# Cross-attention scores from three products of split words in place of one float32 product

## The chip, the cores and the metric

One core of a Trainium2 chip runs the whole program. The metric is the device time of one execution in microseconds (us); lower is better. The engines are called as the profile calls them: PE (matrix products), PEld (PE's weight loads), DVE (vector), ACT (scalar), POOL (GpSimd) and SP (it only issues DMAs here).

## What is computed

A two-layer perceiver block on x of shape (2, 32, 512), with a context of shape (2, 512, 512). The first layer has a quantised mix with the context, self-attention and a mixture of experts. The second has the cross-attention that the change touches, then an attention over heads and a feed-forward part. Cut to the cross-attention:

```python
q = (layernorm(x) @ Wq.T)      # 32 heads of 128, RMS-normed per head, times q_norm_w
k = (ctx @ Wk.T)               # 8 KV heads of 128, RMS-normed per head, times k_norm_w
v = (ctx @ Wv.T)
scores = einsum('bhqd,bhkd->bhqk', q, repeat(k, 4)) / sqrt(128) + mask
out = einsum('bhqk,bhkd->bhqd', softmax(scores), repeat(v, 4))
x = x + concat_heads(out) @ Wo.T
```

## The kernel before

Every engine has its own instruction list, written by hand, and the lists meet only at semaphores. The order on an engine is the order in which the code issues; there is no scheduler.

**K and V.** The context's K and V are made in 32 units of 128 context rows by 512 columns (`fill`, line 334 for the products). A unit is 12 products: four chunks of the inner dimension, each as three products of "split words". Both operands have been split ahead into a high word (a copy in the type float32r, which PE takes in one pass) and a low word (the rest), and high*high + high*low + low*high stands for the float32 product. Units 0 to 7 and 24 to 31 give V, units 8 to 23 give K, which is normalised and transposed into `kT`. The units are spread between the steps of the first layer as filling for PE; the table `FILL` says how many quarter units stand where. The last 54 quarter-chunk products ("rest") run without a break, and one unit ("last") stands behind the first score product.

**The scores and what follows.** There are 16 score units k (8 KV heads g by 2 batches b). Four query heads share a KV head, so a unit is q (128 dims by 4 heads x 32 rows, in `qTx`) against K (128 dims by 512 context rows, in `kT`): one float32 product of 128x128 by 512, line 578. Such a product shows as two records on PE. A PE step k then has the transposes of the softmax of unit k-2 (line 588), the product with V of unit k-3 (line 597), and for every second unit from k=6 on the output projection of one KV head (`out_heads`, line 566). The three score banks are `SBANKS`. Around it, for each unit: DVE takes the row maximum (line 919), ACT the exponential (line 1156), DVE the reciprocal and the scaling (lines 926 and 927), PE transposes, ACT copies the transposed tile to SBUF (line 1165, `ptb`), PE multiplies with V, DVE copies the result out (line 911).

**Order on ACT.** In its step u ACT has the exponential of unit u, then (in u=0) the copy of the last V unit (line 1044), then the copy of the transposed tile of unit u-2.

**POOL.** It raises small tiles to the power -1/2 for the norms (lines 1193, 1197, 1212). From the last K unit to the next layer norm it has nothing to do.

Of the kernel before, what the change touches and what calls it, by code (L numbers as in the profile page):

```python
# [16 lines left out]
F32 = mybir.dt.float32  # L17
F32R = mybir.dt.float32r
BF16 = mybir.dt.bfloat16
ALU = mybir.AluOpType  # L20
ACT = mybir.ActivationFunctionType
AX_X = mybir.AxisListType.X

P = 128
B, S, D = 2, 32, 512
# [7 lines left out]
H, KVH, HD = 32, 8, 128  # L33
# [11 lines left out]
C_N = 450  # L45

FB_EB, FB_SB, FB_SB3, FB_N = 0, 2048, 2304, 2816
# [17 lines left out]
KUNITS = 16  # L65
# [19 lines left out]
silu_in silu_done h_ready hT_psum hT_ready  # L85
qsq_done qms_ready rq_ready qn_ready qnT_psum qTx_ready
kv_unit_done kraw_ready kms_ready kms_eps rk_ready kn_ready kT_psum kT_ready v_ready
sx_done pmax_ready pexp_done pn_ready ptx_psum ptx_ready ox_done otx_ready
lq_done lk_done lv_done lqk_sb lv_sb vg_ready vg2_ones vg2_ready qd_psum kd_psum qd_ready kd_ready ls_done ls_shift le_done
at_ready lo_done lo_ready of_psum of_ready ly_done  # L90
xa_done ge_in ge_done xm_ready xmT_psum xmT_ready f_done fin_ready
# [3 lines left out]
def build(nc, x_d, cst_d, fb_d, rw_d, ctx_d, kv_d, items_d, mask_d, late_d, l1w_d, out_d):  # L95
    with ExitStack() as ctx:
        def sb(name, shape, dt=F32):
            return ctx.enter_context(nc.sbuf_tensor(name, shape, dt))
# [9 lines left out]
        lastw = sb("lastw", [P, 8, SLOT])  # L108
        kT = sb("kT", [P, KVH, B, CTX])
        V = sb("V", [P, 2, TILES, 512])  # L110
        r1 = sb("r1", [P, FB_N])
        r2 = sb("r2", [P, 3072])
        x = sb("x", [T, D])
        xn = sb("xn", [T, D])
        xT = sb("xT", [P, KC, T])
        cst = sb("cst", [P, C_N])
        ksq = sb("ksq", [P, 512])
        kn = sb("kn", [P, 3, 512])
        nmask = kn[:, 2, :]
# [18 lines left out]
        PIECES += [(("c", 1), 512 * c, 512) for c in range(4)]  # L138
        PIECES += [(("w", p), 0, SLOT) for p in (1, 2, 3)]
        ACT_SPLIT_AFTER = {2: (8, 9, 10, 11), 4: (12,), TILES: (13,), 2 * TILES: (14,)}  # L140
        DVE_SPLIT_AFTER = {6: (12,), TILES: (13,), 2 * TILES: (14,)}
        l1w = [lastw[:, i, :].rearrange("p (k n) -> p k n", k=KC) for i in range(5)]
        otx = lastw[:, 5, :].rearrange("p (h t) -> p h t", t=T)
# [33 lines left out]
        of = lastw[:, 5, 0:256].rearrange("p (i t) -> p i t", i=4)  # L177

        xm, xmT = lastw[0:T, 5, 256:320], lastw[0:T, 5, 320:384]

        SBANKS = (6, 0, 1)
        QPARTS = [(n, 8 * j, 8 * j + 8) for j, n in enumerate((3, 4, 5, 6))]
# [24 lines left out]
        def bank(n):  # L207
            return ps[:, n, :]
# [101 lines left out]
        def _(pe):  # L310
# [242 lines left out]


            NU = KVH * B
            pe.wait_ge(s["kT_ready"], KUNITS)
            pe.wait_ge(s["qTx_ready"], 8)

            def out_heads(g):
                i = I_XO + g  # L560
                item(i)
# [8 lines left out]

            for k in range(NU + 3):
                if k < NU:
                    g, b = k // B, k % B
                    if k >= 3:
                        pe.wait_ge(s["pmax_ready"], k - 2)
                    elif k:
                        pe.wait_ge(s["v_ready"], KUNITS - 2 + k)
                    pe.matmul(bank(SBANKS[k % 3]), qTx[:, g, b, :], kT[:, g, b, :],  # L578
                              start=True, stop=True).then_inc(s["sx_done"], 1)
                    if k == 0:  # L580
                        fill("last")
                u = k - 2
                if 0 <= u < NU:
                    pe.wait_ge(s["pn_ready"], u + 1)
                    if u >= 2:
                        pe.wait_ge(s["ptx_ready"], u - 1)
                    for j in range(4):
                        mm = pe.transpose(ps[:, (2, 5)[u % 2], P * j:P * j + P], pb[u % 3][:, P * j:P * j + P], ident)  # L588
                    mm.then_inc(s["ptx_psum"], 1)
                u = k - 3  # L590
                if 0 <= u < NU:
                    g, b = u // B, u % B
                    pe.wait_ge(s["ptx_ready"], u + 1)
                    if u >= 2:
                        pe.wait_ge(s["otx_ready"], u - 1)
                    for j in range(4):
                        mm = pe.matmul(ps[:, 3 + u % 2, 0:P], V[:, g // 4, 4 * b + j, HD * (g % 4):HD * (g % 4) + HD],  # L597
                                       ptb[u % 2][:, P * j:P * j + P], start=(j == 0), stop=(j == 3))
                    mm.then_inc(s["ox_done"], 1)
                if u >= 3 and u % 2 == 1:  # L600
                    out_heads(u // 2 - 1)
# [409 lines left out]

        @block.scalar
        def _(act):
            def evac(name):
                n0, n1 = FILL_TO[name]
                for n in range(n0, n1):
                    u = n // 4
                    ki = turned(n)
                    if ki is not None:
                        act.wait_ge(s["kT_psum"], ki + 1)  # L1020
                        g, b, c = 4 * (ki // TILES), ki % TILES // 4, ki % 4
                        act.activation(kT[:, g:g + 4, b, P * c:P * c + P],  # L1022
                                       bank(2).rearrange("p (g n) -> p g n", g=4), ACT.Copy).then_inc(s["kT_ready"], 1)
                    if n % 4 != 3:
                        continue
                    act.wait_ge(s["kv_unit_done"], u + 1)
                    k = key_of(u)
                    if k is not None:
                        if k >= 3:
                            act.wait_ge(s["kT_psum"], k - 2)  # L1030
                        act.activation(kn[:, k % 3, :], bank(u % 2), ACT.Copy).then_inc(s["kraw_ready"], 1)  # L1031
                        act.wait_ge(s["kraw_ready"], k + 1)
                        if k >= 2:
                            act.wait_ge(s["rk_ready"], k - 1)
                        if k:
                            act.wait_ge(s["kms_ready"], k)
                        for g in range(4):
                            head = slice(HD * g, HD * g + HD)
                            ins = act.activation(ksq[:, head], kn[:, k % 3, head], ACT.Square,  # L1039
                                                 scale=float(HD ** -0.5), accum_out=kms[k % 2][:, g:g + 1])  # L1040
                        ins.then_inc(s["kms_ready"], 1)
                    else:
                        v = value_of(u)
                        act.activation(V[:, v // TILES, v % TILES, :], bank(u % 2), ACT.Copy)\  # L1044
                           .then_inc(s["v_ready"], 1)
                    for i in ACT_SPLIT_AFTER.get(u, ()):
                        split(i)

            def split(i):

                key, lo, n = PIECES[i]
                act.wait_ge(s[f"raw_in{i}"], 16)
                if key[0] == "w" and key[1] >= 2:
                    act.wait_ge(s["kv_unit_done"], TILES * (key[1] - 1))
                act.activation(hi_lo[key][0][:, lo:lo + n], raw[key][:, lo:lo + n], ACT.Copy)\
                   .then_inc(s["high_done"], 1)
# [96 lines left out]
            for u in range(NU + 2):  # L1153
                if u < NU:
                    act.wait_ge(s["pmax_ready"], u + 1)
                    act.activation(pb[u % 3], pb[u % 3], ACT.Exp, bias=pmx[:, u:u + 1], scale=-1.0,  # L1156
                                   accum_out=psm[:, u:u + 1]).then_inc(s["pexp_done"], 1)
                if u == 0:
                    evac("last")
                if u >= 2:  # L1160
                    v = u - 2
                    act.wait_ge(s["ptx_psum"], v + 1)
                    if v >= 2:
                        act.wait_ge(s["ox_done"], v - 1)
                    act.activation(ptb[v % 2], bank((2, 5)[v % 2]), ACT.Copy).then_inc(s["ptx_ready"], 1)  # L1165

            copy_xT(4)
            copy_qk(lambda out, src: act.activation(out, src, ACT.Copy), act, 0)
# [14 lines left out]
        def _(pool):  # L1183
            def evac(name):
                for u in ended(*FILL_TO[name]):
                    k = key_of(u)
                    if k is not None:
                        pool.wait_ge(s["kms_ready"], k + 1)
                        pool.tensor_scalar(kms[k % 2], kms[k % 2], LN_EPS, None, ALU.add).then_inc(s["kms_eps"], 1)  # L1189
                        pool.wait_ge(s["kms_eps"], k + 1)  # L1190
                        if k >= 2:
                            pool.wait_ge(s["kn_ready"], k - 1)
                        pool.tensor_tensor(rk[k % 2], kms[k % 2], nhalf, ALU.pow).then_inc(s["rk_ready"], 1)  # L1193

            def rsqrt_var(n):
                pool.wait_ge(s["var_ready"], n + 1)
                pool.tensor_tensor(rstd, ve, nhalf[0:T, 0:1], ALU.pow).then_inc(s["rstd_ready"], 1)  # L1197
# [15 lines left out]
            evac("q0")  # L1213
            evac("rest")
            evac("last")
            rsqrt_var(4)
            pool.memset(vg2[:, DK, :], 1.0).then_inc(s["vg2_ones"], 1)
            pool.wait_ge(s["vg2_ones"], 1)
# [90 lines left out]
```

## Time and profile before

| | us |
|---|---|
| median of three executions (lowest, highest) | 262.77 (261.64, 268.03) |
| the profiled execution, whole time | 262.14 |
| its span in the trace | 260.3 |
| last run of K/V products without a break | 155.99 to 168.26 |
| first score product to the end of the cross-attention's products | 168.26 to 223.76 |
| the rest, with the attention over heads and the feed-forward part | 223.76 to 260.3 |

The whole time is 1.84 us more than the span, so a change of the span is read as the same change of the time. The profiled execution was 0.63 us below the median. The granted clock of PE is given as a share of its 2.4 GHz, and was 0.984 over the span.

### The profile page before, as it was taken

The page shows a single profiled execution, that of the slowest core. Times are in us where ns is not written, and L with a number is a line of the kernel's source. Part 1 is how long each engine was busy: PE and PEld are TensorE (multiplying, and loading weights), DVE is VectorE, ACT ScalarE, POOL GpSimd, SP SyncE. Part 2 cuts the span into 40 slices and gives each one's busy share as a digit, 9 for nine tenths or more (in the row PEclk, how much of TensorE's full clock was granted, in tenths as well). Part 3 has the DMA queues.
Part 4 walks back from the last instruction along what each step waited for, and adds up shares of the span by engine and source line. Part 5 has one row for each costly group of instructions (what it writes and reads, how often), then busy time and mean ns, then how long its engine had stood idle before and what let it go on. Part 6 is the DMA issues. An engine that isn't in the chain of part 4 may idle for free.

```text
span 260.3 us, 4551 instructions
## 1 busy us (share of the span) xinstructions
PE 246.0 (94%) x1811; PEld 164.7 (63%) x1811; DVE 112.4 (43%) x319; ACT 107.4 (41%) x289; POOL 31.1 (12%) x52
## 2 busy tenths in 40 slices
PE   8989999999998999599999999999999999998794
PEld 2667798877352658133788888757666667465451
DVE  2788743662851404423423210046444451347253
ACT  4688103837241144513597732246444341004000
POOL 1000000243010012113133310000000000110010
PEclk9999999999999999889999999999999999999898
DMA  5999939639599999089940001049974100000000
GB/s 177 350 409 420 416 96 353 263 116 423 210 332 423 427 418 423 37 292 389 420 193 0 0 4 40 3 145 423 431 291 157 68 3 0 3 1 3 5 0 20
DMA packets 9093, 53.25 MB, mean 205 GB/s; under 512 B 1200, under 2 KB 1456, under 8 KB 3184
## 3 DMA queue, kind: packets, MB, share of 16 engines
q1 hardware_dynamic: 9072, 52.97, 52.1%
q8 instruction: 14, 0.23, 0.4%
q14 instruction: 7, 0.06, 0.1%
HBM read 52.83 MB, written 0.13 MB: 203 GB/s over the span
## 4 chain that ended last, share of the span: by engine, by line
PE 82%; DMA 6%; DVE 4%; ACT 4%; issue 1%; SPq 1%; POOL 0%; DVEq 0%; ACTq 0%; POOLq 0%
PE ps L334 30%; PE ps L545 6%; PE ps L597 6%; PE ps L566 6%; PE ps L578 5%; PE ps L365 5%; PE ps L458 3%; DMA ring<-in_items 3%; PE ps L404 3%; PE ps L508 3%; PE ps L588 3%; DMA kT<-in_kv 3%; PE ps L343 3%; PE ps L349 2%; PE ps L621 1%
## 5 line engine op out<-in xcount | busy, mean ns | idle before, releaser
L334 PE MATMUL ps<-wsp,cts 128*128 128x512 f32 x384 | 95.5, 399 | 0.6 <-DVE wsp L708 0.6
L334 PEld LDWEIGHTS ps<-wsp,cts 128*128 128x128 f32 x384 | 70.1, 188 | 18.0 <-issue 2.5
L919 DVE CUSTOM_DVE_ANT_0 r<-ps,kn 128x512 f32<-128x512 f32 x16 | 11.1, 691 | 32.0 <-PE ps L578 32.0
L698 DVE TENSOR_SCALAR kn<-kn,sc 128x128 f32<-128x128 f32 x64 | 13.9, 281 | 22.2 <-POOL sc L1193 22.2
L1156 ACT ACTIVATE r<-r,sc 128x512 f32<-128x512 f32 x16 | 11.6, 726 | 24.2 <-DVE sc L919 24.2
L1039 ACT ACTIVATE ksq<-kn 128x128 f32<-128x128 f32 x64 | 19.1, 299 | 0.5
L545 PE MATMUL ps<-ring,xT 128*64 128x512 f32 x64 | 16.1, 655 | 3.0 <-ACT xT L1060 3.0
L1197 POOL TENSOR_TENSOR sc<-sc 64x1 f32<-64x1 f32 x6 | 3.7, 608 | 124.3 <-DVE sc L727 91.1
L1044 ACT ACTIVATE V<-ps 128x512 f32<-128x512 f32 x16 | 9.6, 597 | 19.9 <-PE ps L334 19.8
L597 PE MATMUL ps<-r,V 128*128 128x128 f32 x128 | 17.0, 277 | 0.1
L1193 POOL TENSOR_TENSOR sc<-sc 128x4 f32<-128x4 f32 x16 | 16.7, 1043 | 1.3
L578 PE MATMUL ps<-kT,r 128*128 128x512 f32 x32 | 16.8, 612 | 0.0
L597 PEld LDWEIGHTS ps<-r,V 128*128 128x128 f32 x128 | 15.5, 192 | 0.5 <-ACT r L1165 0.5
L458 PE MATMUL ps<-ring,xT 128*64 128x512 f32 x64 | 14.8, 598 | 0.8 <-DMA ring<-in_items 0.8
L566 PE MATMUL ps<-ring,lastw 128*64 128x256 f32 x128 | 15.4, 385 | 0.0
L1031 ACT ACTIVATE kn<-ps 128x512 f32<-128x512 f32 x16 | 9.5, 595 | 9.3 <-PE ps L334 9.2
L588 PEld LDWEIGHTS ps<-cst,r 128*128 128x128 f32 x64 | 7.8, 141 | 8.8 <-issue 5.3
L1022 ACT ACTIVATE kT<-ps 128x512 f32<-128x512 f32 x16 | 9.4, 588 | 8.9 <-PE ps L343 8.9
L1189 POOL TENSOR_SCALAR sc<-sc 128x4 f32<-128x4 f32 x16 | 4.0, 247 | 71.6 <-ACT ksq L1039 70.7
L545 PEld LDWEIGHTS ps<-ring,xT 128*64 128x64 f32 x64 | 4.7, 148 | 12.2 <-issue 9.1
L1039 ACT ACTIVATION_READ_ACCUMULATOR ksq<-kn 128x1 f32 x64 | 12.0, 188 | 0.0
L566 PEld LDWEIGHTS ps<-ring,lastw 128*64 128x64 f32 x128 | 8.6, 136 | 4.5
(197 smaller groups left out, 302.3 us busy)
## 6 DMA issues: line engine op xcount, KB each, us to landing
ring<-in_items SPq DMA_DIRECT2D x34, 1024.0 KB, 9.2
lastw<-in_l1w SPq DMA_DIRECT2D x5, 1024.0 KB, 8.9
kT<-in_kv SPq DMA_DIRECT2D x12, 256.0 KB, 5.9
V<-in_ctx SPq DMA_DIRECT2D x2, 1024.0 KB, 9.7
kT<-in_kv SPq DMA_DIRECT2D x2, 1024.0 KB, 9.9
lastw<-in_late SPq DMA_DIRECT2D x1, 1416.0 KB, 15.5
r<-in_fb SPq DMA_DIRECT2D x1, 1408.0 KB, 6.0
V<-in_kv SPq DMA_DIRECT2D x1, 1024.0 KB, 10.1
```

The lines of the kernel that those rows point to most:

```text
L334: mm = pe.matmul(bank(u % 2), a, w, start=(kc == 0 and q == 0), stop=(kc == KC - 1 and q == 2))
L365: mm = pe.matmul(halves(n)[h], lhs[:, kc, :], w[:, kc, 256 * h:256 * h + 256], start=(start and kc == 0), stop=(stop and kc == KC - 1), sk ...
L458: mm = pe.matmul(ps[T * h:T * h + T, n, :], xT[:, 2 * a + k, :], w[:, k, h, :], start=(a == 0 and k == 0), stop=(a == 1 and k == 1))
L545: mm = pe.matmul(ps[T * h:T * h + T, (3, 4, 6, 7)[m], :], xT[:, 2 * a + k, :], w[:, k, h, :], start=(a == 0 and k == 0), stop=(a == 1 and ...
L566: mm = pe.matmul(halves(7)[h], otx[:, GH * g + j, :], w[:, j, 256 * h:256 * h + 256], start=(g == 0 and j == 0), stop=(g == KVH - 1 and j ...
L578: pe.matmul(bank(SBANKS[k % 3]), qTx[:, g, b, :], kT[:, g, b, :], start=True, stop=True).then_inc(s["sx_done"], 1)
L588: mm = pe.transpose(ps[:, (2, 5)[u % 2], P * j:P * j + P], pb[u % 3][:, P * j:P * j + P], ident)
L597: mm = pe.matmul(ps[:, 3 + u % 2, 0:P], V[:, g // 4, 4 * b + j, HD * (g % 4):HD * (g % 4) + HD], ptb[u % 2][:, P * j:P * j + P], start=(j ...
L698: ins = dve.tensor_scalar(cols, cols, rk[v % 2][:, g:g + 1], None, ALU.mult)
L1039: ins = act.activation(ksq[:, head], kn[:, k % 3, head], ACT.Square, scale=float(HD ** -0.5), accum_out=kms[k % 2][:, g:g + 1])
L1156: act.activation(pb[u % 3], pb[u % 3], ACT.Exp, bias=pmx[:, u:u + 1], scale=-1.0, accum_out=psm[:, u:u + 1]).then_inc(s["pexp_done"], 1)
L1193: pool.tensor_tensor(rk[k % 2], kms[k % 2], nhalf, ALU.pow).then_inc(s["rk_ready"], 1)
```

## The change

The score product is made as the K/V products are, from split words:

- ACT gets a function `high(u)`: two copies to float32r, of K (128x512, to `khi`) and of q (128x128, to `qhi`), for unit u. From u=2 on it waits for the score product of unit u-2, since the buffers alternate. Units 0 and 1 are made behind the V copies of K/V units 27 and 28 (`HIGH_FROM`), unit u+2 at the end of ACT's step u.
- POOL gets two subtractions per unit, raw minus high, of the same shapes (to `klo` and `qlo`). It waits for both high words of the unit.
- PE's score product becomes three products 128x128 by 512, and PE waits for all four split tiles of the unit (`sh_ready`, `sl_ready`) ahead of them, in place of one wait for all of `kT` and `qTx` ahead of the loop.
- The split tiles lie over memory that is free at that time (`spl`, over parts of `r1`, `xT`, `ksq` and `kn`). No DMA is added or moved.

```diff
@@ names of the split tiles
+        khi, klo = [spl[:, 7 + i, :] for i in range(2)], [spl[:, 4 + i, :] for i in range(2)]
+        qhi, qlo = [spl[:, 6, P * i:P * i + P] for i in range(2)], [spl[:, 6, P * i:P * i + P] for i in (2, 3)]
@@ tensor engine
-            pe.wait_ge(s["kT_ready"], KUNITS)
-            pe.wait_ge(s["qTx_ready"], 8)
...
-                    g, b = k // B, k % B
                     if k >= 3:
                         pe.wait_ge(s["pmax_ready"], k - 2)
                     elif k:
                         pe.wait_ge(s["v_ready"], KUNITS - 2 + k)
-                    pe.matmul(bank(SBANKS[k % 3]), qTx[:, g, b, :], kT[:, g, b, :],
-                              start=True, stop=True).then_inc(s["sx_done"], 1)
+                    pe.wait_ge(s["sh_ready"], 2 * k + 2)
+                    pe.wait_ge(s["sl_ready"], 2 * k + 2)
+                    for q, (a, w) in enumerate(((qhi, khi), (qhi, klo), (qlo, khi))):
+                        mm = pe.matmul(bank(SBANKS[k % 3]), a[k % 2], w[k % 2], start=(q == 0), stop=(q == 2))
+                    mm.then_inc(s["sx_done"], 1)
@@ scalar engine
+            def high(u):
+
+                if u >= 2:
+                    act.wait_ge(s["sx_done"], u - 1)
+                act.activation(khi[u % 2], kT[:, u // B, u % B, :], ACT.Copy).then_inc(s["sh_ready"], 1)
+                act.activation(qhi[u % 2], qTx[:, u // B, u % B, :], ACT.Copy).then_inc(s["sh_ready"], 1)
...
+                    if u == HIGH_FROM:
+                        act.wait_ge(s["kT_ready"], KUNITS)
+                        act.wait_ge(s["qTx_ready"], 8)
+                    if u in (HIGH_FROM, HIGH_FROM + 1):
+                        high(u - HIGH_FROM)
...
                     act.activation(ptb[v % 2], bank((2, 5)[v % 2]), ACT.Copy).then_inc(s["ptx_ready"], 1)
+                if u + 2 < NU:
+                    high(u + 2)
@@ gpsimd
+            for u in range(KVH * B):
+                pool.wait_ge(s["sh_ready"], 2 * u + 2)
+                pool.tensor_tensor(klo[u % 2], kT[:, u // B, u % B, :], khi[u % 2].bitcast(F32), ALU.subtract)\
+                    .then_inc(s["sl_ready"], 1)
+                pool.tensor_tensor(qlo[u % 2], qTx[:, u // B, u % B, :], qhi[u % 2].bitcast(F32), ALU.subtract)\
+                    .then_inc(s["sl_ready"], 1)
```

Where the instructions stand. ACT before, from the run of V copies (line 1044, which is line 1058 in the changed kernel) into the first exponentials (line 1156, later 1175) and copies of transposed tiles (line 1165, later 1184):

```order
93 L1044 ACTIVATE V<-ps 128x512 x5
94 L1156 ACTIVATE r,sc<-r,sc 128x512
95 L1044 ACTIVATE V<-ps 128x512
96 L1156 ACTIVATE r,sc<-r,sc 128x512 x2
97 L1165 ACTIVATE r<-ps 128x512
98 L1156 ACTIVATE r,sc<-r,sc 128x512
```

ACT in the changed kernel, the same stretch (lines 1025 and 1026 are the two copies of `high`):

```order
93 L1058 ACTIVATE V<-ps 128x512 x2
94 L1025 ACTIVATE spl<-kT 128x512
95 L1026 ACTIVATE spl<-r 128x128
96 L1058 ACTIVATE V<-ps 128x512
97 L1025 ACTIVATE spl<-kT 128x512
98 L1026 ACTIVATE spl<-r 128x128
99 L1058 ACTIVATE V<-ps 128x512 x2
100 L1175 ACTIVATE r,sc<-r,sc 128x512
101 L1058 ACTIVATE V<-ps 128x512
102 L1025 ACTIVATE spl<-kT 128x512
103 L1026 ACTIVATE spl<-r 128x128
104 L1175 ACTIVATE r,sc<-r,sc 128x512
```

The high words of units 0 and 1 stand ahead of the first exponential, those of unit 2 behind the copy of the last V unit.

PE before, from the last K/V products into the scores (line 578), with the transposes of line 588 and the V products of line 597:

```order
74 L334 MATMUL ps<-wsp,cts 128x512 x54
75 L578 MATMUL ps<-kT,r 128x512
76 L334 MATMUL ps<-wsp,cts 128x512 x12
77 L578 MATMUL ps<-kT,r 128x512 x2
78 L588 MATMUL ps<-cst,r 128x128 x4
79 L578 MATMUL ps<-kT,r 128x512
80 L588 MATMUL ps<-cst,r 128x128 x4
```

PE in the changed kernel (the scores are line 585, the K/V products line 342, the transposes line 595):

```order
74 L342 MATMUL ps<-wsp,cts 128x512 x54
75 L585 MATMUL ps<-spl 128x512 x3
76 L342 MATMUL ps<-wsp,cts 128x512 x12
77 L585 MATMUL ps<-spl 128x512 x6
78 L595 MATMUL ps<-cst,r 128x128 x4
79 L585 MATMUL ps<-spl 128x512 x3
80 L595 MATMUL ps<-cst,r 128x128 x4
```

Nothing has moved on PE; each score product has become three.

## Rows read from the trace of the kernel before

**Rows 1.** The page: PE's busy time, and the chain's shares by engine.

```profile
PE 246.0 (94%) x1811; PEld 164.7 (63%) x1811; DVE 112.4 (43%) x319; ACT 107.4 (41%) x289; POOL 31.1 (12%) x52
...
PE 82%; DMA 6%; DVE 4%; ACT 4%; issue 1%; SPq 1%; POOL 0%; DVEq 0%; ACTq 0%; POOLq 0%
```

**Rows 2.** Chain that ended last, 155 to 195: start us, us, what.

```profile
155.99 12.27 PE ps L334 x54
168.26 0.86 PE ps L578 x2
169.12 2.77 PE ps L334 x12
171.89 0.87 PE ps L578 x2
...
174.14 0.66 PE ps L588 x4
174.79 0.86 PE ps L578 x2
...
181.62 0.86 PE ps L578 x2
182.48 0.44 PE ps L588 x4
182.91 0.89 PE ps L597 x8
183.81 1.88 PE ps L566 x16
185.68 1.06 PE ps L578 x2
...
188.07 0.86 PE ps L578 x2
...
194.52 0.86 PE ps L578 x2
```

**Rows 3.** Timeline, ACT and DVE: start us, us, engine, line, tiles [idle before].

```profile
171.93 0.60 ACT L1044 ACTIVATE V<-ps 128x512 f32<-128x512 f32 x1 [1.07 <-PE ps L334]
...
182.51 0.69 DVE L919 CUSTOM_DVE_ANT_0 r<-ps,kn 128x512 f32<-128x512 f32 x1 [0.69 <-PE ps L578]
...
183.25 0.73 ACT L1156 ACTIVATE r<-r,sc 128x512 f32<-128x512 f32 x1 [0.89 <-DVE sc L919]
183.32 0.49 DVE L927 TENSOR_SCALAR r<-r,sc 128x512 f32<-128x512 f32 x1
...
183.97 0.58 ACT L1165 ACTIVATE r<-ps 128x512 f32<-128x512 f32 x1
```

**Rows 4.** ACT's copies to float32r and its 128x128 squares: ns min/median/max, forms.

```profile
L1055 ACT ACTIVATE cts<-kT x8: 617/626/636, 3.7 to 18.5; 128x512 fp32r<-128x512 f32 x8
...
L1039 ACT ACTIVATE ksq<-kn x64: 293/296/315, 46.8 to 149.4; 128x128 f32<-128x128 f32 x64
```

**Rows 5.** Groups of instructions on POOL: count, busy us, mean ns, idle before.

```profile
L1193 POOL TENSOR_TENSOR sc<-sc 128x4 f32<-128x4 f32 x16 | 16.7, 1043 | 1.3
...
L1222 POOL COPY kn<-kn 32x256 f32<-32x256 f32 x4 | 1.6, 394 | 6.5 <-DVE kn L949 6.3
...
L1298 POOL MEMSET const-float32-1.0<- 128x1 f32 x1 | 0.1, 100 | 0.0
```

**Rows 6.** Timeline, 49.5 to 53, a POOL instruction beside a DVE one.

```profile
49.97 2.29 DVE L708 TENSOR_TENSOR wsp<-kT,wsp 128x2048 fp32r<-128x2048 f32 x1 [2.16 <-ACT wsp L1055]
...
51.83 0.53 POOL L1189 TENSOR_SCALAR sc<-sc 128x4 f32<-128x4 f32 x1 [2.27 <-ACT ksq L1039]
...
55.23 0.23 POOL L1189 TENSOR_SCALAR sc<-sc 128x4 f32<-128x4 f32 x1 [1.67 <-ACT ksq L1039]
```

**Rows 7.** Stretches: width, busy PE PEld DVE ACT POOL, PEclk, DMA share, GB/s.

```profile
104.00:108.00 4.00, 1.00 (x9) 0.52 (x9) 1.25 (x5) 3.82 (x11) 1.29 (x3) 1.00 0.17 72
108.00:112.00 4.00, 4.00 (x12) 1.21 (x14) 1.91 (x1) 0.00 (x0) 0.00 (x0) 0.58 0.04 8
```

More of the change, by code:

```diff
@@ L87 @@
 kv_unit_done kraw_ready kms_ready kms_eps rk_ready kn_ready kT_psum kT_ready v_ready
-sx_done pmax_ready pexp_done pn_ready ptx_psum ptx_ready ox_done otx_ready
+sh_ready sl_ready sx_done pmax_ready pexp_done pn_ready ptx_psum ptx_ready ox_done otx_ready
 lq_done lk_done lv_done lqk_sb lv_sb vg_ready vg2_ones vg2_ready qd_psum kd_psum qd_ready kd_ready ls_done ls_shift le_done
@@ L110, in build @@
         V = sb("V", [P, 2, TILES, 512])
-        r1 = sb("r1", [P, FB_N])
         r2 = sb("r2", [P, 3072])
@@ L114, in build @@
         xn = sb("xn", [T, D])
+        cst = sb("cst", [P, C_N])
+        with nc.sbuf_tensor("spl", [P, 9, 512], F32R) as spl:
+            pass
+        r1 = sb("r1", [P, FB_N])
         xT = sb("xT", [P, KC, T])
-        cst = sb("cst", [P, C_N])
         ksq = sb("ksq", [P, 512])
@@ L140, in build @@
         ACT_SPLIT_AFTER = {2: (8, 9, 10, 11), 4: (12,), TILES: (13,), 2 * TILES: (14,)}
+        HIGH_FROM = 27
         DVE_SPLIT_AFTER = {6: (12,), TILES: (13,), 2 * TILES: (14,)}
```

## The prediction

> **What bounds the kernel now.** I read the page's head first: PE is busy 94% of the span, and 82% of the chain that ended last is PE's [rows 1]. So the first question is what PE's own work costs, and the second whether the new suppliers keep pace with it. The chain in the score stage [rows 2] is to be read as a list of PE's work with hardly a gap. A score takes 0.86 us, the transposes 0.44, the V product 0.89, an output projection 1.88. From score to score that is 2.19 us in a step without a projection, and from unit 6 on a pair of steps, one of them with a projection, is 188.07 to 194.52, 6.45 us. DVE and ACT wait for PE there (idle 0.69 and 0.89 us before their first instruction of a unit [rows 3]). That makes PE the bound, but it doesn't tell how long a way from one score to the next but one would be, and the change puts exactly such a way in.
>
> **Gain on PE.** The three products are of the K/V products' kind. 54 of those in a row took 12.27 us, 0.227 us each [rows 2]. Three make 0.68, and 12 behind a float32 product took 2.77 against 2.72 by that pace, so I take 0.69. A float32 score takes 0.86. Each unit saves 0.17 us; 16 units save 2.7 us at most.
>
> **Units 0 and 1.** ACT makes their high words behind the V copies of units 27 and 28, in a run in which it does one 0.60 us copy per 2.7 us of products, and POOL is idle. I cost them at nothing. Without that cover they would cost what unit 2 costs below.
>
> **Cost of a split.** ACT needs 0.62 for the 128x512 copy to float32r [rows 4], and 0.28 for the 128x128 one (estimate: the 0.296 us square of that shape, without its accumulator, rounded down). Together 0.90 us. POOL has no subtraction of this shape in the trace, so it is bounded. A copy of 256 columns took 0.394 us and a fill of one column 0.100 [rows 5]; the difference is 1.15 ns per column for one input. If a second input costs nothing, 512 columns take 0.69 and 128 take 0.25 us: with 0.05 between them p = 1.0 us for a unit. If the two inputs are read one behind the other, 2.3 ns per column, they take 1.28 and 0.39: p = 1.7 us. If every two-input instruction on POOL has in addition the 1.04 us that one on 4 columns takes [rows 5], less the 0.10 already counted, p = 3.6 us. I take 1.7: the one-input copy is the nearest row by kind, the 1.04 us row is a power, whose work per column is another. A gain is excluded, since POOL did nothing there before.
>
> The Trainium skill (GPSIMD Engine Reference, section 3.1) has 4497 ns for a two-input add of 2048 columns on this engine. As an estimate from that page, 512 columns would be 1.12 us and 128 would be 0.28, so p near 1.5, and the sum below would be 0.6 us less. No row here shows it.
>
> **Unit 2 is late.** ACT reaches its high words only behind the copy of the last V unit, which ends at 171.93 + 0.60 = 172.53 [rows 3]. Adding 0.90 for the copies, 0.08 to POOL, p = 1.70 and 0.05 to PE gives 175.26. Before, this score followed the one of unit 1 at 171.89 + 0.87 = 172.76 [rows 2]. That is 2.50 us lost.
>
> **The loop from score k to score k+2.** Behind a score come, in this order: 0.69 for the products, 0.06 to DVE, 0.74 from the start of the maximum to the start of the exponential (182.51 to 183.25), 0.72 to the start of ACT's tile copy (183.97), 0.58 for it [rows 3], 0.90 for the two high words, 0.08, p = 1.70, 0.05 back to PE, and 0.22 because the first weights of a PE that stood waiting are loaded in the open (four transposes behind a wait took 0.66, behind running work 0.44 [rows 2]). The loop is 5.74 us. What waits behind PE's new wait is all of its step: transposes, V product, projection. Behind the transposes in turn waits ACT's next tile copy, and behind the V product DVE's copy out.
>
> PE's own work for two steps without a projection is 2 x (0.69 + 0.44 + 0.89) = 4.04 us, less than the loop, so the loop sets the pace from score 2 to 4 and from 4 to 6: 11.48 us, where before it took 181.62 - 172.76 = 8.86. That is 2.62 lost, and 0.22 more for score 6's own open weight load. From unit 6 on a pair of steps has a projection, and PE needs 6.45 - 2 x 0.17 = 6.11 us against a loop of 5.74. There the supply is hidden, with 0.37 us to spare, and each of the ten scores 6 to 15 gains its 0.17.
>
> **The sum.** 2.50 + 2.62 + 0.22 - 10 x 0.17 = +3.6 us. Against the profiled execution's own 262.14 us that is 265.8 us. The median of the three runs is 0.63 us higher, which I leave inside the range. What comes behind the cross-attention only shifts. Its weights landed long before (DMAs for it are issued behind the last K/V unit, whose products aren't late).
>
> **Rivals.** (1) *POOL is quick.* With p = 1.0 each of the three latency-bound places (unit 2 and two loops) gets 0.7 shorter: 3.6 - 2.1 = +1.5, 263.6 us. Even at p = 0 it is 3.6 - 5.1 = -1.5, 260.6 us; ACT's part alone holds scores 2, 4 and 6 back. For it speaks that POOL's copy takes only 1.15 ns a column; against it, that two inputs are read. (2) *POOL becomes the bound, and the kernel is slower.* The loop overtakes PE's 6.11 us at p = 1.70 + 0.37 = 2.07. From there a microsecond of p costs 3 in the first part and 4.5 more in the pairs from 6 to 15. At p = 2.07 the sum is 3.6 + 1.1 = 4.7, and the 2% (5.25 us) that a measurement of this kernel can tell from no change is reached at p = 2.14. At the upper bound, p = 3.6: 3.6 + 3 x 1.9 + 4.5 x 1.53 = +16.2, 278 us. For it speaks the 1.04 us of every power on 4 columns, against it the 0.39 us copy.
>
> (3) *DVE and POOL keep each other out.* In the rows, POOL's small scalar instruction normally takes 0.23 us; started at 51.83 while DVE subtracted two tiles (49.97 to 52.26), it took 0.53 and ended as that subtraction had ended [rows 6]. In this stage the DVE instruction that stands out is the scaling, which takes 0.49 us for 512 columns where the maximum takes 0.69 [rows 3], once per unit. It comes just when POOL would start on a unit in the startup: the scaling of unit k follows the maximum of unit k+1, about 3.4 to 3.9 us behind score k, and POOL starts at 3.8. If it holds POOL for up to 0.49 us at the three latency-bound places, the sum is 3.6 + 1.5 = +5.1, 267.2 us; the other order, POOL first, delays only a scaling that PE asks for behind score k+2, and is free. From unit 6 on the 0.37 to spare takes most of it. By the Trainium skill (SBUF — State Buffer, "SBUF: two separate sides") the two share a port pair that goes to one of them for a whole instruction, if DVE runs in a two-port mode or reads two SBUF inputs; by that rule the change has this cost, and the row at 51.83 agrees.
>
> (4) *PE's clock falls.* PE would stand 2.5 us before score 2 and 1.7 (5.74 less 4.04) before scores 4 and 6. Where it had been busy only 1.00 of 4 us, the granted clock of the next 4 us was 0.58 of 2.4 GHz [rows 7], which gives away about 4 x (1 - 0.58) = 1.7 us of PE's work. Here it would still be busy over half of the time, which speaks against. With it: +5.3, 267.4 us.
>
> **How the numbers follow.** The forecast has 0.47, rival 1 0.14, rival 2 0.12, rival 3 0.15, rival 4 0.12. The range goes from 262.5 (p between 0.5 and 1.0) to 270.5 (both rivals 3 and 4 on top, or p near 2.3); only rival 2's upper part and the lowest corner of rival 1 are out, and these are under 2 in 10. Slower by over 2%, above 268.0 us, are rival 2 and the upper half of the cases 3 and 4 together with the median's offset: 0.22. Faster by over 2%, below 257.5, no case gives, since even the full gain on PE is 2.7 us: 0.02. The rest, 0.76, is within 2%.
>
> **What would show it.** Right: a POOL pair of 1.7 us per unit; PE idle about 2.5 us before score 2, released by POOL; scores 2, 4, 6 about 5.7 us apart; then pairs of 6.1 us without a wait for POOL; three score products at 0.23 us each. Rival 1: pairs of POOL near 1.0. Rival 2: PE waits for POOL at every second score to the end. Rival 3: POOL subtractions of two lengths, the long ones beside the scaling. Rival 4: a granted clock below 1.00 between 172 and 195. I am wrong if ACT's copies are held by something that I took for idle, if PE's products of mixed type cost more than 0.69 for three, or if a subtraction into float32r takes POOL another path than a copy.

## The result and the profile after

The changed kernel takes 265.85 us, median of 17 executions (263.43 to 274.5), the kernel before 262.67 (258.51 to 269.81, 17). The ratio is 1.0186, 95% interval 1.0143 to 1.023. Taken once more on another occasion it was 1.0079 (1.0042 to 1.0116). The two intervals don't overlap. Both say slower, neither shows 2% with its whole interval, and why they differ is not settled. Some executions have a granted clock near 0.95 over their span and are about 3% longer; they are in the medians and not in any ratio, and the profiles of two experiments below (high words first, low words on DVE) are of that kind, though the clock in their score stage was 1.00.

Whole times vary by several microseconds from run to run, so I use a measure that a trace gives: from the start of the first score product to the end of the last output projection. Before it is 223.76 - 168.26 = 55.50 us. The changed kernel has 227.26 - 167.48 = 59.78 in its first profile and 59.22 in its second, 4.3 and 3.7 more. In the first pair of profiles the whole time grew by only 1.65 us (262.14 to 263.79): the stage began 0.78 us earlier, and what comes behind it took 1.9 us less (see "The tail" below).

The changed kernel's page, the rows that answer to [rows 1]:

```profile
PE 242.4 (93%) x1827; PEld 168.1 (64%) x1827; DVE 119.7 (46%) x319; ACT 118.8 (45%) x321; POOL 59.5 (23%) x84
...
PE 78%; DMA 6%; ACT 5%; DVE 4%; POOL 2%; issue 1%; SPq 1%; DVEq 0%; ACTq 0%; POOLq 0%
```

PE has less work (246.0 before, 242.4 now), and its share of the chain falls, while POOL enters the chain (0% before, 2% now). The chain that ended last in the changed kernel, which answers to [rows 2] (start us, us, what; the scores are line 585, the projections line 571):

```profile
167.48 0.69 PE ps L585 x3
168.16 2.75 PE ps L342 x12
...
170.94 0.60 ACT V L1058
171.54 0.52 ACT spl L1025
172.06 0.20 ACT spl L1026
...
172.33 1.27 POOL spl L1239
173.60 0.61 POOL spl L1241
...
174.34 1.52 PE ps L585 x3
...
175.88 0.69 DVE r L926
...
180.73 0.93 PE ps L585 x3
...
182.99 0.70 PE ps L585 x3
...
186.54 0.93 PE ps L585 x3
...
192.90 0.70 PE ps L585 x3
...
199.02 0.70 PE ps L585 x3
```

The first half of the list is the way to score 2 as the prediction had it: V copy, two high words, two subtractions, products. Score 2 starts at 174.34, score 4 at 180.73, score 6 at 186.54: loops of 6.39 and 5.81 us. From score 8 to score 10 it is PE's own 6.12 us. Ahead of score 6 the profile's chain (in the part left out) names ACT's copies for unit 7, which ended at 186.47. The work that score 6 needed is POOL's small subtraction of unit 6: it ended at 185.75 + 0.65 = 186.40, and PE began 0.14 us later, as it did behind POOL ahead of scores 2 and 4. So all three waits are for POOL.

The groups on POOL and DVE in the changed kernel (ns min/median/max, first and last start):

```profile
L1239 POOL TENSOR_TENSOR spl<-kT,spl x16: 1267/1279/1289, 160.7 to 212.8; 128x512 fp32r<-128x512 f32 x16
...
L1241 POOL TENSOR_TENSOR spl<-r,spl x16: 453/464/651, 162.0 to 214.0; 128x128 fp32r<-128x128 f32 x16
...
L934 DVE TENSOR_SCALAR r<-r,sc x16: 486/488/1552, 172.4 to 217.9; 128x512 f32<-128x512 f32 x16
```

The large subtraction takes 1.28 us, as the prediction's bound had it in which both inputs are paid for. The small one takes 0.46, and in the chain 0.61. The scaling on DVE (line 934, before line 927 with 0.49 us each time) now takes up to 1.55 us.

The granted clock in the changed kernel (columns as in [rows 7]; PEclk is the third number from the end):

```profile
172.00:176.00 4.00, 1.66 (x5) 1.31 (x6) 1.96 (x5) 1.79 (x6) 3.51 (x4) 0.81 0.91 356
176.00:180.00 4.00, 3.32 (x19) 2.73 (x17) 3.09 (x8) 3.27 (x9) 1.28 (x2) 0.77 1.01 426
```

PE stood 2.75 us ahead of score 2 and was busy 1.66 us of the first of these stretches. Read in steps of 1 us, the clock was 1.00 until 174, then 0.73, 0.50, 0.50 and 0.56, and 1.00 again from 178; 0.50 is the level of 1.2 GHz. Score 2's products lie in that stretch and took 1.52 us, where those of scores 4 and 6, at 1.00, took 0.93.

### The profile page after: what moved, and what is told of

Its sections match the earlier page's. It is cut to its first block, busy times and chain, and to the rows that moved or that the text cites. A ratio compares the mean times of both kernels' runs of the same rounds, so it can differ in the third digit from the quotient of the medians.

```text
span 261.9 us, 4663 instructions
## 1 busy us (share of the span) xinstructions
PE 242.4 (93%) x1827; PEld 168.1 (64%) x1827; DVE 119.7 (46%) x319; ACT 118.8 (45%) x321; POOL 59.5 (23%) x84
## 4 chain that ended last, share of the span: by engine, by line
PE 78%; DMA 6%; ACT 5%; DVE 4%; POOL 2%; issue 1%; SPq 1%; DVEq 0%; ACTq 0%; POOLq 0%
PE ps L342 30%; PE ps L571 6%; PE ps L466 5%; PE ps L604 5%; PE ps L585 5%; PE ps L373 4%; DMA ring<-in_items 3%; DMA kT<-in_kv 3%; PE ps L412 3%; PE ps L553 3%; PE ps L516 3%; PE ps L351 3%; PE ps L595 2%; PE ps L357 2%; PE ps L628 1%
## 5 line engine op out<-in xcount | busy, mean ns | idle before, releaser
L1239 POOL TENSOR_TENSOR spl<-kT,spl 128x512 fp32r<-128x512 f32 x16 | 20.5, 1279 | 35.9 <-ACT spl L1026 35.5
L585 PE MATMUL ps<-spl 128*128 128x512 f32 x48 | 16.2, 449 | 5.7 <-POOL spl L1241 4.2
L553 PE MATMUL ps<-ring,xT 128*64 128x512 f32 x64 | 14.6, 598 | 3.7 <-ACT xT L1079 3.0
L934 DVE TENSOR_SCALAR r<-r,sc 128x512 f32<-128x512 f32 x16 | 15.0, 937 | 0.6
L466 PE MATMUL ps<-ring,xT 128*64 128x512 f32 x64 | 14.6, 598 | 0.0
L585 PEld LDWEIGHTS ps<-spl 128*128 128x128 f32 x48 | 8.6, 203 | 9.3 <-issue 8.3
```

Of the source, the lines that this page charges most:

```text
L466: mm = pe.matmul(ps[T * h:T * h + T, n, :], xT[:, 2 * a + k, :], w[:, k, h, :], start=(a == 0 and k == 0), stop=(a == 1 and k == 1))
L553: mm = pe.matmul(ps[T * h:T * h + T, (3, 4, 6, 7)[m], :], xT[:, 2 * a + k, :], w[:, k, h, :], start=(a == 0 and k == 0), stop=(a == 1 and ...
L585: mm = pe.matmul(bank(SBANKS[k % 3]), a[k % 2], w[k % 2], start=(q == 0), stop=(q == 2))
L934: dve.tensor_scalar(pb[v % 3], pb[v % 3], prc[:, v:v + 1], None, ALU.mult).then_inc(s["pn_ready"], 1)
L1239: pool.tensor_tensor(klo[u % 2], kT[:, u // B, u % B, :], khi[u % 2].bitcast(F32), ALU.subtract)\
```

## The experiments

All compare with the kernel before, run beside them. "Stage" is the measure of above, from one profile of each kernel; its difference to 55.50 stands behind it. The ratios of "score tiles fixed" and "large subtraction twice" rest on 4 executions, the others on 8 to 11.

| kernel | ratio (95%) | stage, us |
|---|---|---|
| changed kernel, second profile | 1.0079 (1.0042 to 1.0116) | 59.22 (+3.72) |
| score tiles fixed | 0.9898 (0.9818 to 0.9979) | 53.16 (-2.34) |
| POOL left out | 0.9986 (0.9936 to 1.0035) | 53.66 (-1.84) |
| large subtraction twice | 1.0436 (1.0358 to 1.0514) | 67.90 (+12.40) |
| high words first | 1.0003 (0.9960 to 1.0047) | 54.14 (-1.36) |
| last unit later, too | 0.9935 (0.9880 to 0.9991) | 54.05 (-1.45) |
| low words on DVE, too | 1.0066 (1.0029 to 1.0104) | 57.96 (+2.46) |
| kernel before, last unit later | 1.0020 (0.9980 to 1.0060) | 56.18 (+0.68) |

**Score tiles fixed.** What do the products alone bring?

```diff
-                    pe.wait_ge(s["sh_ready"], 2 * k + 2)
-                    pe.wait_ge(s["sl_ready"], 2 * k + 2)
+                    pe.wait_ge(s["sh_ready"], min(2 * k + 2, 4))
+                    pe.wait_ge(s["sl_ready"], min(2 * k + 2, 4))
...
-                if u + 2 < NU:
-                    high(u + 2)
...
-            for u in range(KVH * B):
+            for u in range(2):
```

> Scores 2 to 15 multiply the split tiles of units 0 and 1 again, so the copies on ACT and the subtractions on POOL for units 2 to 15 are left out, and with them the scores' true values. Theory (the products save 0.17 us a unit and all loss is the supply): about 2.7 us below the kernel before, ratio 0.990, pairs of steps of 6.11 us. Rival (the three products cost as much as the float32 one once weight loads count): within 0.5 us of the kernel before.

Measured: 0.9898 and a stage 2.34 us shorter, where 2.7 was expected. The products save 0.17 us a unit, and nearly all of it shows when nothing has to be supplied. The rival is out. From score 4 on PE goes from score to score without a wait, in pairs of 6.14 us (184.30 to 190.44).

**POOL left out.** POOL subtracts for units 0 and 1 only, so the low words of the others are not made. The edit is the last two lines of the one above and the second of its waits.

> ACT's high words are all made, POOL's subtractions only for units 0 and 1, so the low words of units 2 to 15 are stale. Theory (score 2 and the two loops behind it bear POOL's time three times over): 3 x 1.8 us less than the changed kernel, about 1.5 us below the kernel before; scores 2, 4 and 6 still wait for ACT, by some 0.3 to 0.8 us each. Rival (the loss is not POOL's time but ACT's copies in front of the exponential): at least 2 us above the kernel before, with PE waiting for ACT by over 1 us.

Measured: stage -1.84, where -1.5 was expected. The ratio's interval (0.9936 to 1.0035) takes in -1.5 us, which would be 0.9943, and its lower end lies just above -1.84, which would be 0.9930; it takes in no change, too. PE's waits ahead of scores 2 and 3 are 0.76 and 0.27 us in its chain:

```profile
174.03 0.69 PE ps L585 x3
174.72 0.76 issue
175.48 0.94 PE ps L585 x3
...
176.85 0.27 issue
177.13 0.94 PE ps L585 x3
```

Ahead of scores 4 and 6, where 0.3 to 0.8 us had been expected, it has no wait. So ACT's copies alone cost little, and the rival (ACT's copies as the loss) is out. Against the changed kernel's two profiles the stage is 5.6 to 6.1 us shorter, three times 1.9 to 2.0 us, which is what POOL has on the chain (1.27 + 0.61 for the subtractions). The copies on ACT are the same in both kernels, so this pair sets POOL's share apart from ACT's.

**Large subtraction twice.**

```diff
+                pool.tensor_tensor(klo[u % 2], kT[:, u // B, u % B, :], khi[u % 2].bitcast(F32), ALU.subtract)\
+                    .then_inc(s["again"], 1)
+                pool.wait_ge(s["again"], u + 1)
...
```

> Each large subtraction is done twice, the second behind the first: POOL's time per unit goes from 1.75 to about 3.1 us. Theory: the loop becomes 7.1 to 7.5 us, over PE's 6.11, so PE waits for POOL at every second score to the end; 3 x 1.4 + 4.5 x 1.0 to 1.4 = 8.7 to 10.5 us more than the changed kernel. Rival (POOL's time counts only ahead of score 6): about 4.2 us more than the changed kernel, and no wait for POOL behind score 6.

Measured: 12.40 us over the kernel before, 8.1 to 8.7 over the changed kernel, just under the 8.7 of the theory and twice what the rival had. PE's waits in this kernel (for whom, total us, times, longest):

```profile
PE ps L585 <- POOL spl L1244: 11.2, 9, 4.0
```

In the changed kernel the same row is

```profile
PE ps L585 <- POOL spl L1241: 4.2, 2, 2.7
```

With the wait ahead of score 6, which the profile puts down to ACT (see above), there are nine waits in place of three, and the last in the chain ends at 218.18, far behind score 6 (189.46). So POOL's time is hidden behind the projections only up to a point between 1.9 us (its pair on the chain of the changed kernel) and 3.1 us. The prediction set that point at 2.07, which lies in between; no run places it closer.

**High words first.** A way out of the loop: ACT makes them where it waits for DVE. Nothing is left out.

```diff
             for u in range(NU + 2):
+                if u + 2 < NU:
+                    high(u + 2)
                 if u < NU:
                     act.wait_ge(s["pmax_ready"], u + 1)
...
-                if u + 2 < NU:
-                    high(u + 2)
```

> On ACT the high words of unit u+2 stand ahead of the exponential of unit u, where ACT waits for DVE's maximum anyway; nothing is left out. Theory: the way from score k to the split tiles of k+2 falls from 5.7 to about 0.69 + 0.06 + 0.82 + 0.08 + 1.8 = 3.5 us, under the 4.04 us of PE's two steps, so nothing in the stage waits for a split: about 2.5 us below the kernel before, ratio 0.990. Rival (POOL and DVE keep each other out, DVE's scaling takes up to 1.5 us and the transposes wait for it): 0 to 2 us above the kernel before.

Measured: stage -1.36, ratio 1.0003, the stage between the two theories and the ratio on the rival's side. The loops are gone, but one wait is left: unit 3 shares its buffers with unit 1, whose score is run only right ahead of score 2. The chain of this kernel there:

```profile
178.35 0.63 ACT spl L1025
178.98 0.21 ACT spl L1026
...
179.26 1.52 POOL spl L1239
180.78 0.61 POOL spl L1241
...
181.52 0.93 PE ps L585 x3
183.78 0.70 PE ps L585 x3
185.81 0.69 PE ps L585 x3
187.83 0.70 PE ps L585 x3
```

PE waits 1.17 us for it. I had overlooked this buffer when I wrote the expectation; neither theory named it. Behind score 3 the scores stand 2.03 us apart, PE's own pace without a projection. The subtraction takes 1.52 here; more on that below.

**Last unit later, too.** The high words stay ahead of the exponential, as above. Score 1 moves ahead of the last K/V unit, so unit 1's buffers come free early.

```diff
-                    if k == 0:
+                    if k == 1:
                         fill("last")
...
-                if u == 0:
+                if u == 1:
                     evac("last")
```

> Nothing is left out. Beside the high words ahead of the exponential, the last K/V unit stands behind score 1 in place of score 0 on PE, and its copy on ACT one step later, so that the buffers of unit 1 are free before unit 3 needs them. Theory: score 3 no longer waits (about 2 us less than with the high words first alone); the stage from the first score to the end of the products takes 53.0 to 53.3 us against 55.5 before, ratio 0.990. Rival (DVE and POOL keeping each other out costs what is left): 54 us or more, ratio 0.995 or above.

Measured: 0.9935 (0.9880 to 0.9991), the only complete kernel here that is faster than the one before by its interval, if barely, but the stage is 54.05, not 53.0 to 53.3. By the stage that is the rival's side; the ratio's interval takes in both 0.990 and 0.995. The chain gives another cause than the rival's, though:

```profile
171.91 0.61 ACT V L1058
...
172.56 0.98 PE ps L585 x3
...
173.56 0.63 ACT spl L1025
174.19 0.20 ACT spl L1026
174.39 0.72 ACT r L1177 x2
175.11 0.49 ACT r L1186
...
175.64 1.16 PE ps L604 x8
176.80 0.87 PE ps L585 x3
```

The largest wait is the first. Score 2 now stands directly behind the last K/V unit, and PE waits 0.69 us until ACT has copied that unit out. Behind score 2 ACT first makes unit 4's high words and then the exponential and the tile copy for which the V product waits. No DVE or POOL instruction is in this part of the chain. One wait that the chain does not show is DVE's: PE's transposes wait 0.26 us for the scaling, which took 0.48 there, so POOL did not hold it up. The wait for score 3 is gone. A kernel that takes these waits out was not run.

**Low words on DVE, too.** As the last one, but DVE subtracts for units 2 to 15, and POOL's loop ends behind unit 1.

```diff
+                if u + 2 < NU:
+                    v = u + 2
+                    dve.wait_ge(s["sh_ready"], 2 * v + 2)
+                    if u == 0:
+                        dve.wait_ge(s["sl_ready"], 4)
+                    dve.tensor_tensor(klo[v % 2], kT[:, v // B, v % B, :], khi[v % 2].bitcast(F32), ALU.subtract)\
+                        .then_inc(s["sl_ready"], 1)
+                    dve.tensor_tensor(qlo[v % 2], qTx[:, v // B, v % B, :], qhi[v % 2].bitcast(F32), ALU.subtract)\
+                        .then_inc(s["sl_ready"], 1)
```

> As the kernel with the last unit behind score 1, but DVE makes the low words of units 2 to 15 behind the maximum of unit u, and POOL is free. Theory (the two engines only cost each other idle time): DVE then has 1.5 + 0.9 = 2.4 us of work a unit against steps of 2.02 us in the startup and 3.06 on the mean later, so 0.3 to 1 us above the version on POOL. Rival (their keeping each other out is what costs): 0.5 us or more below it.

Measured: 1.0066, which is 1.3% or 3.4 us above the version on POOL, where 0.3 to 1 us was expected: the sign is the theory's, the size is not. The rival is out. I had compared sums of work; what counts is an order in series again. DVE's scaling now stands behind the subtraction, which stands behind ACT's copies, and PE's transposes wait for the scaling, six times and 3.4 us in all:

```profile
202.15 0.90 PE ps L585 x3
...
203.07 0.63 ACT spl L1034
...
203.93 0.69 DVE spl L933
204.63 0.20 DVE spl L935
...
204.94 0.50 DVE r L943
...
205.48 0.66 PE ps L595 x4
```

**Kernel before, last unit later.** Only the place of the last K/V unit changes, on PE and ACT, in the kernel before.

> The kernel before with only the last K/V unit behind score 1. Theory (the gain of the reordered version is the products' 0.17 us a unit): this alone gives 0.5 to 1.2 us, namely PE's wait behind score 2 for DVE's scaling, and stays 1.5 us or more above the reordered version of the changed kernel. Rival (the reordering alone is the gain): within 0.5 us of that version.

Measured: 1.0020 (0.9980 to 1.0060), stage +0.68. The theory's first part fell: instead of 0.5 to 1.2 us gained, the trace has 0.68 lost. PE no longer waits 0.43 us for DVE's scaling, but 0.69 ahead of score 2 for ACT's copy of the last K/V unit, and score 2 behind that wait takes 1.14 in place of 0.87. The second part holds in the stage: the reordered changed kernel is 2.13 us shorter, so its gain is not the reordering's. In the ratios the two intervals just touch (0.9980 to 1.0060 and 0.9880 to 0.9991).

**The changed kernel again.**

> The changed kernel once more, for the granted clock. Theory (PE's idle time ahead of score 2 lowers the clock): again below 1.00 somewhere between score 2 and score 4, and the first loop about 0.6 us longer than the second. Rival (the fall was that one execution's): 1.00 throughout the stage and both loops near 5.8 us. From the first score to the end of the products about 59.2 to 59.8 us either way, 3.7 to 4.3 above the kernel before.

Measured: both loops 5.81 us (scores at 172.53, 178.34 and 184.15), and the clock fell again:

```profile
168.00:172.00 4.00, 1.78 (x8) 1.12 (x6) 2.15 (x4) 2.85 (x8) 1.49 (x2) 1.00 0.45 137
172.00:176.00 4.00, 3.39 (x12) 2.48 (x13) 1.49 (x6) 1.85 (x6) 2.04 (x3) 0.69 1.01 420
```

The fall came back, as the theory had it. What it costs depends on where it falls. In the first profile it lay over score 2's products, which are part of the loop, and the loop was 0.58 us longer. Here the clock was still 1.00 until 173, then 0.77, 0.50, 0.50 and 0.52 until 177: score 2's products took 0.94 us, and those of score 3 took 1.62, in a stretch in which PE has time before score 4. Its wait ahead of score 4 was 0.59 us in place of 1.41. So the theory's 0.6 us for the first loop did not come back.

## Why the prediction was right

The forecast was +3.6 us, 265.8 us in whole time; the median of 17 is 265.85, 3.2 above the median before. That these two agree to 0.05 us is luck: the forecast starts from the profiled execution's 262.14, 0.53 below the median of 17, and the two ratios would make the change 4.9 us and 2.1 us. The stage is the better test, with 3.72 and 4.28 longer. The steps:

**Gain on PE: right.** 0.69 us per score was stated, and 0.69 to 0.70 is in every trace where a score follows running work. Pairs are 6.12 us (stated 6.11). From score 6 to the end of the stage the changed kernel is 1.42 us shorter, where 10 x 0.17 less 0.22 for the open weight load, 1.48, was stated. Fixed tiles gave 2.34 of the 2.7 us of all 16. Behind a projection the score now takes 0.89 instead of 1.06, the same 0.17.

**Units 0 and 1 at nothing: right.** PE has no wait ahead of their scores.

**Cost of a split: right in kind, and wrong in both directions in size.** POOL's large subtraction took 1.28 us, stated 1.28. The small one took 0.46 instead of 0.39, and 0.63 to 0.65 ahead of scores 2, 4 and 6. Between 128 and 512 columns that is (1.279 - 0.464) / 384 = 2.1 ns a column with 0.19 us fixed, against 1.15 ns for the copy with one input [rows 5]: both inputs are paid for. The estimate from the Trainium skill (GPSIMD Engine Reference, section 3.1), p near 1.5, was lower than the measured 1.74. ACT's copies took 0.62 and 0.30, but overlap: 0.52 + 0.20 in the chain, stated 0.90.

**Unit 2 late: right.** Stated 2.50 us; measured from score 0 to score 2, 6.86 and 6.87 us against 172.76 - 168.26 = 4.50 before [rows 2], so 2.36 and 2.37. Most of the difference is score 0's own gain of 0.17, which brings the last K/V unit forward and which the sum left out.

**The loops: right, with terms that cancel.** Stated 5.74; measured 5.81 in three of four, 6.39 in the one under the low clock. Two of 5.81 are 2.76 us lost, stated 2.62. The terms of the loop from score 4 to score 6, first profile:

| part | stated | measured |
|---|---|---|
| score, with the open weight load, to the start of the maximum | 0.97 | 0.96 |
| to the start of the exponential | 0.74 | 0.74 |
| to the start of the tile copy | 0.72 | 0.72 |
| to the start of the high words | 0.58 | 0.48 |
| to the start of POOL | 0.98 | 0.89 |
| POOL's pair | 1.70 | 1.88 |
| to the next score | 0.05 | 0.14 |

ACT's instructions overlap by about 0.1 us where the prediction added full times, POOL's pair was 0.18 longer, and the way back to PE 0.09. That the sum is off by only 0.07 is luck in part. Twice the subtraction and none of it moved the stage by +8.1 to 8.7 and -5.6 to -6.1 us, as a cost that is paid three times up to score 6 and, above a threshold, per pair behind it.

**The sum.** +3.6 was stated. The stage was 3.72 and 4.28 longer. 3.72 is 2.37 + 2.76 - 1.41, stated 2.50 + 2.62 - 1.48; 4.28 has 0.58 more in the loop under the low clock.

**Rival 1 and 2 didn't happen:** p was neither 1.0 nor above 2.07, but 1.9 in the chain. **Rival 3: the mechanism came, the size did not.** DVE and POOL do keep each other out, but in the order that I had called free: POOL's large subtraction started first and DVE's scaling waited (1.22 to 1.54 us in these places). POOL's small subtraction, next in line, then took 0.63 to 0.65 instead of 0.46: the scaling ended at 186.07 and the small subtraction at 186.40 in the rows of the last section. So the price was about 0.2 us in each of three places, 0.5 us, where 1.5 had been set. **Rival 4: wrongly weighed.** I gave it 0.12 and wrote that PE would still be busy over half of the time, which speaks against it. Around score 2 it was busy only 1.66 and 1.78 of 4 us. The clock fell in both profiles of the changed kernel, to 0.81 and 0.77 and to 0.69 and 0.88, and in the one with twice the subtraction, to 0.77 and 0.50, where the first loop was again 0.59 us longer than the second. It stayed at 1.00 between 168 and 192 in the kernel before and with the last unit later, and beside the shorter waits of "POOL left out" (0.76 us) and "high words first" (1.17). The price was 0 to 0.6 us, not 1.7, since PE stood waiting in part of the stretch that followed. The step that failed is thus the treatment of 3 and 4 as alternatives to the forecast: both came together with it, and both were small.

**The tail.** What the sum left out: the clock moves at the end of the kernel, too. Between 244 and 248 it was 0.65 in the kernel before and in the second profile of the changed kernel, and 1.00 in the first. The output projection of the attention over heads took 3.40 us in the kernel before and 1.91 in the changed one:

```profile
245.57 3.40 PE ps L365 x16
```

```profile
248.72 1.91 PE ps L373 x16
```

In the second profile of the changed kernel it took 2.81, so the change alone does not settle it. What does is open. It took back 1.5 us of the 4.28 in the first profile, whose whole time, 263.79, is among the lowest of the 17.

## What to carry to other kernels

Cheaper work for the bound engine is worth its saving only if the new suppliers' way is shorter than the steps it has to fit in: add up the way from one use to the next, not the engines' loads. Look for it where the steps are shortest, at the start of the pipeline, where nothing covers it. If it doesn't fit, move the supplier's instruction to where its engine waits anyway; here that turned +3.7 to +4.3 us of the stage into -1.4, before anything was made faster. In the whole time it was worth 1.0003 (0.9960 to 1.0047), no change from the kernel before; only with the last K/V unit moved as well did the interval end below 1. And a sum that comes out right is checked term by term: here two terms were too long and two too short.

## What the runs showed of the hardware

DVE's scaling of 128x512 float32 in SBUF took 0.49 us in all 16 places whenever POOL was free (before, fixed tiles, POOL left out). Beside a POOL subtraction the two go one behind the other, in either order. POOL first, in the changed kernel:

```profile
184.52 1.27 POOL L1239 TENSOR_TENSOR spl<-kT,spl 128x512 fp32r<-128x512 f32 x1 [1.97 <-ACT spl L1026]
184.53 1.54 DVE L934 TENSOR_SCALAR r<-r,sc 128x512 f32<-128x512 f32 x1
...
185.75 0.65 POOL L1241 TENSOR_TENSOR spl<-r,spl 128x128 fp32r<-128x128 f32 x1
```

DVE first, in the kernel with the high words first:

```profile
185.33 0.49 DVE L934 TENSOR_SCALAR r<-r,sc 128x512 f32<-128x512 f32 x1
185.42 1.54 POOL L1239 TENSOR_TENSOR spl<-kT,spl 128x512 fp32r<-128x512 f32 x1
```

Whoever starts 0.01 or 0.1 us earlier has its normal time, and the other ends 0.28 us (DVE) or 1.14 us (POOL) behind it. That is 0.2 and 0.1 us less than each takes alone, so a small part of its time lies beside the other's. The Trainium skill (SBUF — State Buffer, "SBUF: two separate sides") states this as one shared port pair held for a whole instruction; these rows agree in both orders, up to that small part. The maximum on DVE (one input in PSUM) took at most 0.693 us in all ten traces, beside POOL too.
